# Third cross attention: context kept resident, turned tiles copied by ScalarE, scores of the next batch mixed into the turns

### What does this kernel compute?

```python
    def _L2_xattn_ref(k, q, v):
        ...
        scores = jnp.einsum('bcn,bcm->bnm', k, q) / jnp.sqrt(jnp.float32(input_dim))
        attn = jax.nn.softmax(scores, axis=-1)
        out = jnp.einsum('bnm,bcm->bcn', attn, v)
        return out
    ...
    x = x + jnp.tanh(g_xattn[2]) * _L2_xattn_ref(ctx_4096, _layernorm(x, axis=-1), ctx_4096)
```

### What was edited?

The context is loaded whole, in two transfers, two barriers earlier than the layer needs it, and the transposed context that is already resident is the stationary side of the product. ScalarE, not VectorE, copies the turned tiles, between the exponentials of the next batch. TensorE's order becomes: turns 0 and 1 of batch b, scores 0 of batch b + 1, turn 2, scores 1, turn 3, scores 2 and 3, the product of batch b. VectorE normalises two batches ahead. TensorE's loop over the batches is unrolled.

```diff
@@ -1352,11 +1352,10 @@
 
 
         o = SCR
-        x2_c = [view(take(D), D) for _ in range(2)]
-        x2_cT = [view(take(D), D) for _ in range(2)]
         x2_xn = [view(take(D), D) for _ in range(2)]
         x2_E = [view(take(D), D) for _ in range(KC)]
         x2_ET = [view(take(KC * D), KC * D).rearrange("p (m n) -> p m n", m=KC) for _ in range(2)]
+        x2_c = view(27000, B * D)
         x2_nm = [small[:, 126 + i:127 + i] for i in range(KC)]
         x2_sm = [small[:, 130 + i:131 + i] for i in range(KC)]
         x2_rc = [small[:, 134 + i:135 + i] for i in range(KC)]
@@ -1364,34 +1363,21 @@
         s2_c = [sem(f"x2_context_{i}") for i in range(2)]
         s2_xn, s2_S, s2_mx, s2_E, s2_EN = sem("x2_xn"), sem("x2_S"), sem("x2_max"), sem("x2_E"), sem("x2_E_normed")
         s2_T, s2_ET, s2_Y = sem("x2_T"), sem("x2_ET"), sem("x2_Y")
+        s2_X, n2_X = s0_X, B
 
         def sp_x2(sp):
-            def load(b, u):
-                sp.dma_start(x2_c[u], t["ctx"][ds(b, 1)].rearrange("a p n -> p (a n)")).then_inc(s2_c[u], 16)
-                sp.dma_start(x2_cT[u].rearrange("p (k n) -> p k n", k=KC), t["ctxT"][:, :, ds(b * P, P)])\
-                  .then_inc(s2_c[u], 16)
-            load(0, 0)
-            load(1, 1)
-
-            def later(b, u):
-                sp.wait_ge(s2_Y, b - 1)
-                load(b, u)
-            pairs(sp, 2, B, later)
+            for half in range(2):
+                sp.dma_start(x2_c.rearrange("p (b n) -> p b n", b=B)[:, half * 4:half * 4 + 4, :],
+                             t["ctx"].rearrange("b p n -> p b n")[:, half * 4:half * 4 + 4, :]).then_inc(s2_c[half], 16)
 
         def pe_x2(pe):
-            def product(b, u):
-                pe.wait_ge(s2_ET, b * KC + KC)
-                for m in range(KC):
-                    mm = pe.matmul(bank[:, 4 + u, :], x2_cT[u][:, m * P:(m + 1) * P], x2_ET[u][:, m, :],
-                                   start=(m == 0), stop=(m == KC - 1))
-                mm.then_inc(s2_Y, 1)
-
-            def batch(b, u, first=False):
-                pe.wait_ge(s2_xn, b + 1)
-                pe.wait_ge(s2_c[u], b * 16 + (32 - 16 * u))
-
+            pe.wait_ge(s_cT, 32)
+
+            def batch(b, u, first=False, last=False):
                 def scores(q):
-                    pe.matmul(x2_S[q], x2_c[u][:, q * P:(q + 1) * P], x2_xn[u],
+                    if q == 0:
+                        pe.wait_ge(s2_xn, b + 2)
+                    pe.matmul(x2_S[q], x2_c[:, ds(b * D + (D + q * P), P)], x2_xn[1 - u],
                               start=True, stop=True).then_inc(s2_S, 1)
 
                 def turn(q):
@@ -1402,68 +1388,97 @@
                         mm = pe.transpose(bank[:, 2 + q % 2, m * P:(m + 1) * P], x2_E[q][:, m * P:(m + 1) * P],
                                           eye[:, :])
                     mm.then_inc(s2_T, 1)
+                turn(0)
+                turn(1)
                 for q in range(KC):
-                    scores(q)
+                    if not last:
+                        scores(q)
+                    if q < 2:
+                        turn(q + 2)
+                pe.wait_ge(s2_ET, b * KC + KC)
                 if not first:
-                    product(b - 1, 1 - u)
-                for q in range(KC):
-                    turn(q)
-            batch(0, 0, True)
-            pairs(pe, 1, B - 1, batch)
-            batch(B - 1, 1)
-            product(B - 1, 1)
+                    pe.wait_ge(s2_X, b + (n2_X - 1))
+                for m in range(KC):
+                    mm = pe.matmul(bank[:, 4 + u, :], cT[:, m, ds(b * P, P)], x2_ET[u][:, m, :],
+                                   start=(m == 0), stop=(m == KC - 1))
+                mm.then_inc(s2_Y, 1)
+            pe.wait_ge(s2_c[0], 16)
+            pe.wait_ge(s2_c[1], 16)
+            pe.wait_ge(s2_xn, 1)
+            for q in range(KC):
+                pe.matmul(x2_S[q], x2_c[:, q * P:(q + 1) * P], x2_xn[0], start=True, stop=True).then_inc(s2_S, 1)
+            batch(0, 0, first=True)
+            batch(1, 1, first=True)
+            for b in range(2, B - 1):
+                batch(b, b % 2)
+            batch(B - 1, 1, last=True)
 
         def act_x2(act):
+            def exp(b, q):
+                act.wait_ge(s2_mx, b * KC + (q + 1))
+                act.activation(x2_E[q], x2_S[q], ACT.Exp, bias=x2_nm[q], accum_out=x2_sm[q])
+                act.drain().then_inc(s2_E, 1)
+
+            def turned(b, u, q):
+                act.wait_ge(s2_T, b * KC + (q + 1))
+                act.activation(x2_ET[u][:, :, q * P:(q + 1) * P],
+                               bank[:, 2 + q % 2, :].rearrange("p (m n) -> p m n", m=KC), ACT.Copy).then_inc(s2_ET, 1)
+
             def batch(b, u):
-                for q in range(KC):
-                    act.wait_ge(s2_mx, b * KC + (q + 1))
-                    act.activation(x2_E[q], x2_S[q], ACT.Exp, bias=x2_nm[q], accum_out=x2_sm[q])
-                    act.drain().then_inc(s2_E, 1)
-            pairs(act, 0, B, batch)
+                turned(b, u, 0)
+                turned(b, u, 1)
+                exp(b + 1, 0)
+                turned(b, u, 2)
+                exp(b + 1, 1)
+                turned(b, u, 3)
+                exp(b + 1, 2)
+                exp(b + 1, 3)
+            for q in range(KC):
+                exp(0, q)
+            batch(0, 0)
+            pairs(act, 1, B - 1, batch)
+            for q in range(KC):
+                turned(B - 1, 1, q)
 
         def dve_x2(dve):
             dve_stats(dve, float(P) ** -0.5)
             norm(dve, x2_xn[0], 0, rstd2).then_inc(s2_xn, 1)
+            norm(dve, x2_xn[1], 1, rstd2).then_inc(s2_xn, 1)
 
             def add(b, u):
                 dve.wait_ge(s2_Y, b + 1)
                 dve.scalar_tensor_tensor(out=Xb(b), in0=bank[:, 4 + u, :], scalar=tg(2), in1=Xb(b),
-                                         op0=ALU.mult, op1=ALU.add)
+                                         op0=ALU.mult, op1=ALU.add).then_inc(s2_X, 1)
                 dve_moments(dve, b)
 
-            def batch(b, u, first=False, last=False):
-                if not last:
-                    norm(dve, x2_xn[1 - u], b + 1, rstd2).then_inc(s2_xn, 1)
-
-                def mx(q):
-                    dve.wait_ge(s2_S, b * KC + (q + 1))
-                    dve.tensor_reduce(x2_nm[q], x2_S[q], AX.X, ALU.max, negate=True).then_inc(s2_mx, 1)
-
-                def en(q):
-                    dve.wait_ge(s2_E, b * KC + (q + 1))
-                    dve.reciprocal(x2_rc[q], x2_sm[q])
-                    dve.drain()
-                    dve.tensor_scalar(x2_E[q], x2_E[q], x2_rc[q], None, ALU.mult).then_inc(s2_EN, 1)
-
-                def et(q):
-                    dve.wait_ge(s2_T, b * KC + (q + 1))
-                    dve.tensor_copy(x2_ET[u][:, :, q * P:(q + 1) * P],
-                                    bank[:, 2 + q % 2, :].rearrange("p (m n) -> p m n", m=KC)).then_inc(s2_ET, 1)
-                mx(0)
-                mx(1)
-                en(0)
-                mx(2)
-                en(1)
-                mx(3)
-                en(2)
-                en(3)
-                if not first:
+            def mx(b, q):
+                dve.wait_ge(s2_S, b * KC + (q + 1))
+                dve.tensor_reduce(x2_nm[q], x2_S[q], AX.X, ALU.max, negate=True).then_inc(s2_mx, 1)
+
+            def en(b, q):
+                dve.wait_ge(s2_E, b * KC + (q + 1))
+                dve.reciprocal(x2_rc[q], x2_sm[q])
+                dve.drain()
+                dve.tensor_scalar(x2_E[q], x2_E[q], x2_rc[q], None, ALU.mult).then_inc(s2_EN, 1)
+
+            def batch(b, u, add_behind=True, norm_ahead=True):
+                mx(b, 0)
+                mx(b, 1)
+                en(b, 0)
+                mx(b, 2)
+                en(b, 1)
+                mx(b, 3)
+                en(b, 2)
+                if norm_ahead:
+                    norm(dve, x2_xn[u], b + 2, rstd2).then_inc(s2_xn, 1)
+                en(b, 3)
+                if add_behind:
                     add(b - 1, 1 - u)
-                for q in range(KC):
-                    et(q)
-            batch(0, 0, first=True)
-            pairs(dve, 1, B - 1, batch)
-            batch(B - 1, 1, last=True)
+            batch(0, 0, add_behind=False)
+            pairs(dve, 1, B - 3, batch)
+            batch(B - 3, 1)
+            batch(B - 2, 0, norm_ahead=False)
+            batch(B - 1, 1, norm_ahead=False)
             add(B - 1, 1)
 
 
@@ -1891,8 +1906,8 @@
                 sp.dma_start(view(W + KC * (D + NX), D), t[f"wB{L}"]).then_inc(s_w, 16)
             sp.wait_ge(s_bar, 4 * 3)
             sp.dma_start(cT, t["ctxT"]).then_inc(s_cT, 16)
+            sp_x2(sp)
             sp.wait_ge(s_bar, 4 * 4)
-            sp_x2(sp)
             sp_x3(sp)
             sp_f3(sp)
 
```

### What does the profiler show before the change?

How to read it: one execution, slowest core, us unless ns; L and a number is a source line. 1 busy time by engine, 2 the same in 40 slices (tenths; PEclk the granted TensorE clock), 3 DMA queues, 4 the chain that set the end, 5 groups by cost and what they waited for, 6 DMA issues and landing times.

```text
span 2220.1 us, 24643 instructions
## 1 busy us (share of the span) xinstructions
PE 1858.9 (84%) x7976; PEld 1253.7 (56%) x7976; DVE 1300.2 (59%) x2186; ACT 574.2 (26%) x1774; POOL 379.0 (17%) x300
## 2 busy tenths in 40 slices
PE   5999676999999988788599899898998956899587
PEld 2555353676667664344377677676776745455233
DVE  5899764363636363773744635636546475564686
ACT  1455363131313121221221312313213113111000
POOL 1444232210101000000413213122132123000000
PEclk9899786999999998899699999999999987999779
DMA  4000200001000100120011111111111023000000
GB/s 182 0 0 0 73 1 0 22 3 34 9 27 14 57 23 15 38 90 0 3 44 40 47 58 40 41 55 49 38 35 51 27 59 102 0 0 0 5 14 19
DMA packets 26112, 73.06 MB, mean 33 GB/s; under 512 B 3400, under 2 KB 8840, under 8 KB 22872
## 3 DMA queue, kind: packets, MB, share of 16 engines
q1 hardware_dynamic: 21432, 58.49, 7.6%
q0 software_dynamic: 4640, 14.09, 2.3%
HBM read 64.84 MB, written 7.73 MB: 33 GB/s over the span
## 4 chain that ended last, share of the span: by engine, by line
PE 55%; DVE 19%; issue 11%; DVEq 5%; ACTq 3%; ACT 2%; DMA 2%; POOL 2%; SPq 0%; POOLq 0%
PE bank L71 28%; PE bank L1814 7%; PE bank L893 4%; PE bank L836 4%; DVE slab L1084 2%; PE bank L871 2%; DVE small L424 2%; PE bank L1394 2%; ACTq L956 2%; DVE small L1076 1%; PE bank L1385 1%; DVEq L431 1%; DVE slab L1107 1%; DMA slab<-in_ctxT 1%; PE bank L1845 1%
## 5 line engine op out<-in xcount | busy, mean ns | idle before, releaser
L71 PE MATMUL bank<-x_part,x_part 128*128 128x512 f32 (+2 forms) x2176 | 619.3, 405 | 10.2 <-DVE X L1125 10.1
L71 PEld LDWEIGHTS bank<-x_part,x_part 128*128 128x128 f32 (+2 forms) x2176 | 401.4, 188 | 121.8 <-DVE X L1125 22.9
L986 POOL TENSOR_TENSOR x_part<-slab,x_part 128x2048 fp32r<-128x2048 f32 (+5 forms) x50 | 158.1, 3182 | 406.8 <-ACTq L923 406.0
L953 ACT ACTIVATE slab<-bank,small 128x128 f32<-128x128 f32 (+1 forms) x384 | 149.3, 401 | 187.7 <-DVE small L1076 186.5
L71 PE MATMUL bank<-x_part_-4096_65,x_part 128*128 128x512 f32 x512 | 165.6, 402 | 8.4 <-DVE slab L1055 6.7
L893 PE MATMUL bank<-slab 128*96 128x512 f32 (+1 forms) x256 | 129.6, 608 | 47.8 <-DVE slab L1107 47.8
L1814 PE MATMUL bank<-slab 128*128 128x512 f32 (+1 forms) x384 | 150.1, 548 | 0.7 <-ACT slab L1753 0.7
L836 PEld LDWEIGHTS bank<-slab 96*128 96x128 f32 (+1 forms) x1024 | 127.8, 193 | 25.3 <-issue 24.1
L1076 DVE TENSOR_REDUCE small<-bank 128x4 f32<-128x512 f32 (+1 forms) x96 | 83.1, 866 | 96.5 <-PE bank L836 96.5
L836 PE MATMUL bank<-slab 96*128 96x128 f32 (+1 forms) x1024 | 131.1, 277 | 0.0
L71 PE MATMUL bank<-x_part_-4096_49,x_part 128*96 128x512 f32 x384 | 124.8, 400 | 1.7 <-DVE x_part L1031 1.7
(11 more groups left out here) (241 smaller groups left out, 2831.0 us busy)
## 6 DMA issues: line engine op xcount, KB each, us to landing
slab<-in_wq SPq DMA_DIRECT2D x8, 1024.0 KB, 4.8
slab<-in_wo SPq DMA_DIRECT2D x8, 1024.0 KB, 4.8
slab<-in_ctx SPq DMA_DIRECT2D x16, 256.0 KB, 2.7
slab<-in_ctxT SPq DMA_DIRECT2D x2, 2048.0 KB, 7.7
quantised_gate_up<-slab SPq DMA_DIRECT2D x16, 256.0 KB
slab<-in_wq SPq DMA_DIRECT2D x4, 768.0 KB, 4.3
slab<-in_wo SPq DMA_DIRECT2D x4, 768.0 KB, 5.4
X<-in_x SPq DMA_DIRECT2D x2, 1024.0 KB, 6.8
```

What stands on the lines that cost most here:

```text
L71: mm = pe.matmul(to, l, r, start=first and i == 0, stop=last and i == 2)
L953: act.activation(Eb[b % 2][:, at:at + nk], bank[:, 2 * (b % 2) + at // 512, at % 512:at % 512 + nk], ACT.Exp, bias=nm[b % 2][:, h:h + 1], ...
L986: pool.tensor_tensor(low_[0:n], w[0:n], high[0:n].bitcast(F32), ALU.subtract)
```

### How long did it take before?

| what | number |
|---|---|
| time, median of 3 runs | 2216.75 us (2216.61 to 2221.14) |
| span of the profiled execution | 2220.1 us |
| busy over the span: TensorE, VectorE, ScalarE, GpSimd | 84%, 59%, 26%, 17% |
| DMA queue of the loads, share of 16 engines | 7.6% |
| busy from 912 to 1002 us (90 us of this layer): TensorE, VectorE, ScalarE | 75.99, 67.38, 21.78 us |
| granted TensorE clock from 912 to 1002 us | 0.92 of full speed |

### What happened to the run time?

Run time went down by 1.1%.

| kernel | median us | runs | ratio to before, 95% interval |
|---|---|---|---|
| before | 2217.07 | 2216.61 to 2221.14 | |
| changed | 2194.35 | 2192.75 to 2196.13 | 0.9893 [0.9879, 0.9907] |

The kernel became faster by about 1.1%. The forecast of 2200.5 us had the direction and the place, but only 16 of 22.7 us.

What follows compares the result with a forecast made beforehand. The prediction took a cycle through each batch's context load, not one engine, to bound the layer. At 9.9 us a batch the layer would fall from 99.0 to 83 us, 16 us less, giving 2200.5 us, range 2194 to 2208.

Steps and rivals of the forecast that it cites:

- the price of a batch: In the layer's steady part, the forecast time TensorE needs per full batch after the change: 9.9 us.
- TensorE's own work: Per batch on TensorE after the change: scores 3.70, product 3.45 and two double turns of 1.04 us each, 9.2 us.
- The new wait for the fourth copy: Before each product: the fourth turned tile's copy stands behind the next batch's second exponential on ScalarE, put at 0.7 us.
- The sum by parts: Layer on TensorE: first scores 6.3 us, seven full batches 69.5, last batch about 7, so 83 in place of 99.0.
- the ring: Cycle per batch before: product ends, next context load is issued and lands after 3.04 us, then scores and product; 12.65 us.
- the copies leave VectorE: In the layer, the change takes copies of turned tiles off VectorE; a like copy on ScalarE takes 0.60 us.
- the early load is free: In the layer before, where queues are almost idle, the context's early load should cost nothing.
- the layers behind do not change: After this layer nothing should change, so the 16 us gain reaches the kernel's end in full.
- the slow pace of TensorE: Rival: new alternation keeps TensorE slow throughout, some 15 us a batch, kernel about 2237 us; chance of slower 0.03.
- The waits of 3 us: Waits between batches that the change removes, named as speaking against TensorE staying slow throughout.

### Why the time fell by 22.7 us, and why the forecast was 6 us short

The main cause: between the product of one batch and the scores of the next, TensorE waited for two things side by side, the load of the next context and VectorE's queue (an add, statistics, four copies of turned tiles). The change took both away, the first by keeping the context resident, the second by giving the copies to ScalarE. With both edits and TensorE's old order the kernel took 2196.72 us, 21.1 us less than the one before by the medians; the change took 2194.35 us, 22.7 us less. The loads alone gave 10.9 us, the copies alone 2.8 us. In the traces the layer shrank from 99.0 to 77.55 us; 6.7 us of that is TensorE's clock, which no longer fell between the batches.

The step of the forecast that failed is the price of a batch: 9.9 us, summed from 9.2 us of TensorE's own work and 0.7 us of a new wait. Measured it is 9.16 us, on the mean of the six from 912.16 to 967.12 us, and TensorE's own work in it is 8.6 us.

- TensorE's own work, 9.2 us: mis-sized. The forecast took the scores at 3.70 us, their time behind a wait, the product at 3.45 us, and each double turn at 1.04 us, its duration in the timeline. Such durations overlap: each of the eight records of a double turn lasts 0.27 us, but the next one starts 0.11 us after it. Without a wait ahead of them the scores take 3.44 and the product 3.45 us in the chain (kernel with the loads alone), and a double turn 0.87 us (changed kernel): 3.44 + 3.45 + 2 x 0.87 = 8.6.
- The new wait for the fourth copy, 0.7 us: the form was right, the chain runs through first scores, maximum, exponentials and copy. 9.16 - 8.6 leaves about 0.55 us.
- The sum by parts: six batches at 9.16 instead of 9.9 us make 4.6 us, the first scores 1.05 us (5.25 instead of 6.3) and the last batch 0.3 us (6.7 instead of 7), while the first of the seven batches, which still waits for the first exponentials and divisions, took 10.6 us, 0.7 us more. So the layer is 77.55 instead of 83 us, which is nearly all of what the forecast was short of.
- That the load bounds the ring and the turns hide inside the wait for it: half right. In the kernel before, the chain of waits ran through the load in six of the seven gaps from one batch's scores to the next's, but TensorE stood idle for it only 0.07 to 0.46 us after the last turn:

```profile
936.03 1.22 PE L1402 MATMUL bank<-eye,slab 128*128 128x128 f32 x8 [1.62 <-DVE slab L1450]
...
937.66 3.70 PE L1394 MATMUL bank<-slab 128*128 128x512 f32 x8 [0.41 <-DMA slab<-in_ctxT]
...
947.29 1.23 PE L1402 MATMUL bank<-eye,slab 128*128 128x128 f32 x8 [1.62 <-DVE slab L1450]
948.59 5.40 PE L1394 MATMUL bank<-slab 128*128 128x512 f32 x8
```

The turns end at 937.25 and 948.52 us, and the longer wait of 1.62 us is for VectorE's copy (L1450). With the load taken out alone a batch still took 10.59 us, where those with fast scores had taken about 11.0, because VectorE's add, statistics and first copy now stood in the chain. A chain names the path that ended last, not how close the second one was. The forecast's sum did not suffer, since the change takes both paths away. The 12.65 us that it gives for a batch before is one with slow scores; five of the seven distances from scores to scores were 10.9 to 11.1 us.
- That the copies leave VectorE was named without a price. Once the loads are out it is worth about as much as they are: 10.2 us more in TensorE's old order (2206.91 to 2196.72 us by the medians), and 6.3 us in the mixed one (16.4 us less with VectorE copying, 22.7 us with ScalarE).
- Nothing was said of the mixed order alone. It is worth little here: 9.20 us a batch in the old order and 9.16 us in the mixed one.
- That the early load is free and that the layers behind do not change: held as far as the traces show. The layer ahead took as long with the early load as without, and what lies behind the last product differs by 1.7 us between the two profiled executions, whose work there is the same.
- That the slow pace of TensorE would not stay: right, and part of the gain that the forecast took in by counting every batch at the better pace. In the kernel before three of the seven batches behind the first had scores of 5.3 to 5.4 us instead of 3.7, and the last product took 5.41 instead of 3.71 us, 6.7 us together. In the changed kernel the granted clock is 1.00 from 908 to 971 us. The waits of 3 us that the forecast named as the reason are the load's length; TensorE itself stood idle 1.62 and up to 0.46 us, with turns between.

### What carries over to other kernels?

When the chain of waits runs through a load, look at what else ends just before it: removing the load is worth only the distance to the second path (here about 0.4 us a batch, and what TensorE's clock gave back), unless that one is moved too. Two parts that gave 10.9 and 2.8 us alone gave 21.1 us together by the medians; in the traces the layer shrank by 9.6, 2.2 and 20.5 us. For the time of a stretch of matmuls take the distance from start to start, or the lengths in the chain where nothing was waited for, and not the durations of groups, which overlap at each border.

### What did the hardware show that was not expected?

- TensorE's clock fell behind short waits. In a batch of the kernel before the engine sat idle 1.62 us for a copy and 0.07 to 0.46 us for the load, with a double turn between, and in three batches the granted clock then went from 2.4 to 1.2 GHz (0.69 on the mean from 948.5 to 954.0 us, around one batch's scores); with the loads alone taken out, the 1.62 us stayed and the clock stayed at 1.00 behind the first batch. The Trainium skill (TensorE: Matmul & The Clock Gate, Part 1, "What's actually happening") says that a monitor sets the clock by how busy the engine has been recently. These rows agree only as far as the slow stretches all begin behind waits: why the clock fell in some batches and not in their neighbours, behind nearly the same waits, no run here shows. The last product is the plainest case: behind waits of 1.42 and 0.78 us it took 5.41 us in the kernel before and 3.71 us with the loads alone taken out.
- A small wait that goes away can so be worth more than its length: taking out the load, some 0.4 us a batch, brought 2.9 us by itself and 5.0 us in three scores that were no longer slow. This rests on one trace of each kernel, but the steady batches ran at a clock of 1.00 in all four traces without those loads, and the three traces with them all have slow scores.
- ScalarE copies a turned tile (128 x 512 fp32 out of a bank) in 0.596 us on the mean, VectorE in 0.682 us.
